# Moving four heads' state matmuls ahead of the inner matmuls in a chunked retention layer

**Trace summary.** One profiled execution on the slowest core, in us unless ns is written; L12 is line 12 of the kernel. 1 busy time (PEld: TensorE's weight loads), 2 busy tenths in 40 slices (PEclk: granted clock), 3 DMA queues, 4 the chain that ended last, 5 costly groups with the idle time before them and its releaser, 6 DMA issues.

```text
span 3110.7 us, 29009 instructions; the slowest of 8 cores (3086.7 to 3110.7 us)
## 1 busy us (share of the span) xinstructions
PE 1659.9 (53%) x8174; PEld 832.9 (27%) x8174; DVE 1232.0 (40%) x2293; ACT 648.9 (21%) x1196; POOL 207.0 (7%) x336
## 2 busy tenths in 40 slices
PE   0056556565655656655656465555665555643233
PEld 0022222323232323222232323232322223322121
DVE  1013426262625344352626262525345262624433
ACT  0012222212221222222221222121222222220000
POOL 0100000000000000000000000000000000000100
PEclk7576768686776877776878677787777776876555
DMA  7882354545353543434454545253453434433476
GB/s 131 107 217 96 101 176 142 176 142 176 118 175 107 162 156 115 172 109 159 142 176 142 176 135 175 93 177 137 132 173 109 167 116 149 142 122 102 139 255 208
DMA packets 156946, 459.24 MB, mean 148 GB/s; under 512 B 14197, under 2 KB 26486, under 8 KB 146294
## 3 DMA queue, kind: packets, MB, share of 16 engines
q1 hardware_dynamic: 110262, 277.02, 27.8%
q0 software_dynamic: 37312, 113.26, 13.7%
q10 hardware_dynamic: 9216, 67.11, 5.6%
HBM read 432.17 MB, written 58.72 MB: 158 GB/s over the span
## 4 chain that ended last, share of the span: by engine, by line
PE 35%; DVE 19%; DMA 16%; ACT 16%; issue 10%; POOL 2%; DVEq 1%; ACTq 1%; POOLq 0%; SPq 0%
DMA wp<-wproj_bf 7%; PE PA L572 6%; DMA wqkvg_bf<-wqkvg 4%; PE PA L506 4%; PE PB L506 4%; PE PA L759 3%; PE PC L382 3%; PE PB L759 3%; PE PC L572 3%; DMA outT<-out_sb 2%; ACT v_sb L582 2%; PE PD L572 2%; DVE gst L697 2%; DVE gst L694 2%; ACT gate_sb L582 2%
## 5 line engine op out<-in xcount | busy, mean ns | idle before, releaser
L572 PE MATMUL PA<-wnb,lnx_sb 128*128 128x512 bf16 x1024 | 337.5, 414 | 49.6 <-ACT v_sb L582 27.8
L371 DVE TENSOR_TENSOR ao_sb<-qs_sb 128x1024 bf16<-128x1024 bf16 x64 | 44.3, 692 | 776.1 <-ACT qs_sb L368 776.1
L572 PE MATMUL PC<-wnb,lnx_sb 128*128 128x512 bf16 x512 | 213.7, 417 | 237.6 <-ACT v_sb L582 212.0
L759 PE MATMUL PA<-ggT_sb,wp 128*128 128x256 bf16 x1024 | 237.5, 321 | 136.2 <-DMA wp<-wproj_bf 108.8
L506 PE MATMUL PA<-wnb,lnx_sb 128*128 128x512 bf16 x512 | 172.4, 421 | 166.9 <-DMA wnb<-wqkvg_bf 151.7
L759 PE MATMUL PB<-ggT_sb,wp 128*128 128x256 bf16 x1024 | 237.8, 321 | 24.8 <-ACT pe_sc L770 24.8
L572 PE MATMUL PD<-wnb,lnx_sb 128*128 128x512 bf16 x512 | 211.5, 413 | 14.8 <-ACT v_sb L582 6.6
L506 PE MATMUL PB<-wnb,lnx_sb 128*128 128x512 bf16 x512 | 167.9, 413 | 3.4 <-ACT qbf L517 3.4
L453 POOL DMA_DIRECT2D wnb<-wqkvg_bf x128 | 69.6, 544 | 1424.3 <-PE PB L506 960.8
L759 PEld LDWEIGHTS PA<-ggT_sb,wp 128*128 128x128 bf16 x1024 | 105.7, 113 | 201.7 <-issue 176.0
L572 PEld LDWEIGHTS PA<-wnb,lnx_sb 128*128 128x128 bf16 x1024 | 101.9, 104 | 199.0 <-issue 108.0
(11 more groups left out here) (216 smaller groups left out, 2702.7 us busy)
## 6 DMA issues: line engine op xcount, KB each, us to landing
wnb<-wqkvg_bf SPq DMA_DIRECT2D x256, 512.0 KB, 5.8
wp<-wproj_bf SPq DMA_DIRECT2D x256, 512.0 KB, 6.4
wnb<-wqkvg_bf POOLq DMA_DIRECT2D x128, 512.0 KB, 5.0
x<-xt ACTq DMA_DIRECT2D x16, 1024.0 KB, 4.8
tab<-tabs ACTq DMA_DIRECT2D x16, 1024.0 KB, 6.9
xp<-xp_sb ACTq DMA_DIRECT2D x16, 1024.0 KB, 8.1
x<-xp POOLq DMA_DIRECT2D x16, 1024.0 KB, 8.6
outT<-out_sb ACTq DMA_DIRECT2D x16, 1024.0 KB, 4.9
```

The source lines that it names most:

```text
L371: S.op("vector", lambda E, a=a, b=b: E.tensor_tensor(xsq_fl[:, a:b], xbf_fl[:, a:b], xbf_fl[:, a:b], ALU.mult), reads=[xbf_fl[:, a:b]], wr ...
L572: S.op("tensor", lambda E, m=m, k=k, P=P, wb=wb: E.matmul(P, lnx_sb[:, k, m * 128:(m + 1) * 128], wb[:, k % 4, :], start=(k == 0), stop=(k ...
L759: S.op("tensor", lambda E, vtp=vtp, sub=sub, vt=vt, f=f, P=P, fo=fo: E.matmul(P[:, fo:fo + C], wp_sb[vtp % 4][:, sub, f * 128:(f + 1) * 12 ...
```

**Starting point.**

| | before |
|---|---|
| time, median of 3 runs (us) | 3129.92 (3108.94 to 3152.51) |
| profiled execution: its time / span of its slowest core (us) | 3112.22 / 3110.7 |
| TensorE matmul busy | 1659.9 us, 53% |
| VectorE busy | 1232.0 us, 40% |
| ScalarE busy | 648.9 us, 21% |
| chain that ended last: PE / DVE / DMA / ACT / issue | 35% / 19% / 16% / 16% / 10% |

**Task.**

```python
h = layernorm(x)
qkv = h @ W_qkv                      # q, k: 1024 wide, v: 2048 wide
q, k = rotary(q), rotary(k)          # 8 heads: 128 (q, k), 256 (v)
ret = (q @ k.T) * 128 ** -0.5 * decay_mask
out = ret @ v                        # per head
normed = groupnorm(out)              # per token and head
x = x + (silu(h @ W_g) * normed) @ W_proj
x = x + ffn(layernorm(x))            # one of 8 experts for each sequence
```

**Modification.**

`kvstate` is split in its two matmuls (`kv_mms`) and its two VectorE instructions (`kv_upd`). The matmuls of heads 0 to 3 are put between the scores and the inner matmuls. Their updates follow the inner matmuls; then come the matmuls of heads 4 to 7, and then their updates. The instructions themselves are the same.

```diff
-        def kvstate(h):
+        def kv_mms(h):
             P = PC if h % 4 < 2 else PE_
             ko = (h % 2) * 256
             S.op("tensor", lambda E, h=h, ko=ko, P=P: E.matmul(
...
+        def kv_upd(h):
+            P = PC if h % 4 < 2 else PE_
+            ko = (h % 2) * 256
             S.op("vector", lambda E, h=h, ko=ko, P=P: E.tensor_tensor(
                 st_tmp[:], P[:, ko:ko + 256],
                 st_bf[:, h * 256:(h + 1) * 256], ALU.add),
...
         for h in range(HH):
             scores(h)
             sevac(h)
+        for h in range(4):
+            kv_mms(h)
         for h in range(HH):
             inner(h)
-        for h in range(HH):
-            kvstate(h)
+        for h in range(4):
+            kv_upd(h)
+        for h in range(4, HH):
+            kv_mms(h)
+        for h in range(4, HH):
+            kv_upd(h)
```

**Effect.** New time over old: 0.9754, so faster.

| | before | changed |
|---|---|---|
| time, median of 10 runs each (us) | 3113.2 (3104.07 to 3152.51) | 3040.24 (3021.2 to 3068.17) |
| ratio to before, 95% interval | | 0.9754 (0.9728 to 0.9779) |
| span of the slowest core in the profiled execution (us) | 3110.7 | 3057.6 |
| TensorE's waits for VectorE's reads at line 661 (us) | 81.3 | 39.5 |
| VectorE busy (us) | 1232.0 | 1230.1 |

The kernel became faster by 2.46%, which is 0.0246 * 3113.2 = 77 us. The ratio is taken over the nine runs on either side in which the chip was in the faster of two states that it shows (means 3037.5 and 3114.2 us); the medians of all ten lie 73 us apart. The same instructions run; VectorE is as busy as before. In the changed kernel L675 is VectorE's read of a state sum from PSUM (L671 before) and L680 its write of `st_bf` (L676 before).

A forecast was written before the change was run, and what follows sets the result against it. The prediction took TensorE and VectorE taking turns in the state stage as the bound; 50 us from an earlier projection plus 9 us of clock make 59 us, 3129.9 - 59 = 3071 us, range 3042 to 3103 us.

The forecast's parts named there:

- That the saved time reaches the end: After the state stage VectorE idles 9.09 us until the projection is evacuated, so an earlier projection moves the whole round forward.
- That the early matmuls are free: Eight state matmuls, some 1.7 us at half clock, fit into TensorE's 2.23 us wait for the last scores.
- The strongest way to be slower: Early matmuls wait for head 6's scores and push inner matmuls back 1.7 us, 16 times: 3157 us; slower by over 2%: 0.04.
- The stage, forecast 3.3 us shorter: State stage: projection starts near 1634.2 in place of 1637.49, after head 3's read; 15 times 3.3 is 50 us.
- The clock, forecast at 0.6 us a round: Projection after the state stage: a shorter stage may keep the clock up, 0.6 us on average, 9 us in sum.

**Why the direction was right and the size too small.**

**The main cause.** The kernel became 77 us faster (ratio 0.9754, 0.9728 to 0.9779) because TensorE no longer takes turns with VectorE in the state stage, where TensorE forms each head's new state sum and VectorE reads it from PSUM and updates the state. The stage follows the inner matmuls, which read the old state, and ends at the next chunk's first projection matmul. It took 7.98 us before and 3.77 us after, the mean of 8 cores and 15 rounds, and 15 * 4.21 is 63 us of the gain; most of the rest is the clock. Three experiments show it. With the matmuls of heads 0 to 3 put back behind the inner ones, but still together, 67 us of the 77 stayed (ratio 0.9784). With heads 0 to 3 early as in the change, but heads 4 to 7 each followed by its own update, no gain clear of noise stayed (ratio 0.9984, 0.9954 to 1.0014). With the waits of both orders filled by spare matmuls, so that both ran at full clock, the new order was still 0.0185 or 58 us ahead (0.9725 against 0.991).

The turns themselves come from the scheduler's waits, and not from the algorithm: an odd head's matmuls write one half of a PSUM tile and were made to wait for VectorE's read of the other half. Of VectorE's reads of the state sums, the data make a head's matmuls need only that of the head four before it, whose sum they overwrite. Whether exact waits, in the old order, would gain as much was not tried.

**That the saved time reaches the end: right.** The forecast argued that VectorE idles for 9.09 us until the projection is evacuated, so that the whole round moves forward with it. In the profiled executions the first projection matmuls of successive rounds lay 161.6 to 162.5 us apart on cores 0 to 3, the mean of each, where they lay 166.8 to 167.4 apart before: 5.0 us less. Stage, pass (the matmuls of the first projection pair) and inner matmuls together are 4.21 + 0.76 + 0.23 = 5.20 us shorter, and 15 times that is 78 us, against 77 measured. On cores 4 to 7 the round became only 4.2 us shorter (167.5 to 163.3). There the trace of the changed kernel has stretches with a granted clock of 0.81 (28 us of them from 1910.6 us on core 6), 8 to 11% of the time, and the trace of the kernel before has none; that this is the reason was not tried.

**That the early matmuls are free: right.** The eight matmuls of heads 0 to 3, which now stand ahead of the inner ones, run at half clock in the wait for the scores, which is 0.37 us long after them; the time from the last score matmul to the first inner one is 2.27 us, where it was 2.28. The strongest way to be slower, that they push the inner matmuls back and end at 3157 us, therefore didn't happen. What they are worth is small: kept together but put back, the kernel was 9 us slower by the ratios (0.9784 against 0.9754), and the intervals overlap.

**The stage, forecast 3.3 us shorter, measured 4.21: this is the step that failed, a term too small by 15 * 0.9 = 14 us.** The forecast let VectorE's first read start "perhaps 0.2 us sooner", behind the inner matmuls. It starts 9 us sooner: at 1608.92, with the inner matmuls ending at 1617.81. Reading the old state beside them is harmless; only the write of the new state must wait. So one read less stands in the chain, and the fourth read ends 2.99 us after the inner matmuls (mean of all rounds); the forecast had it end at 1633.6, 3.75 us after their end at 1629.85. Made to wait for the last inner matmul, this one read moved the end of the fourth to 3.50 us and lengthened the stage to 4.48 us (ratio 0.9808, 0.9754 to 0.9862, which alone would not decide). Of the other 0.25 us, 0.21 are three steps of VectorE from a write to the next read, each 0.07 us shorter than before. The choice of round added 0.34 us: the round that the forecast was read from has a stage of 7.64 us, and the mean of all is 7.98. Against that, the projection starts 0.78 us after the fourth read, and not 0.6.

**The clock, forecast at 0.6 us a round, measured 0.76 us in the pass and 0.23 us in the inner matmuls: right in kind, a little small.** Before the change none of 120 first projection passes (15 rounds on 8 cores) ran at full clock; after it 50 did. The inner matmuls gained because the early ones stand before them: they took 8.46 us before and 8.23 us after, their granted clock rose from 0.73 to 0.83, and with the early matmuls put back they took 8.47 us again. What the clock is worth by itself is seen in the old order with its waits filled by spare matmuls: 28 us (ratio 0.991). The Trainium skill, page "TensorE: Matmul & The Clock Gate", section "Part 1: The HAM clock gate (the "warmup" mystery)", says that "the default state is throttled, and activity releases the throttle"; the filled waits agree with it: the granted clock was 1.00 through the stage and the pass of the round looked at, where it was 0.87 and 0.77 in those of the kernel before.

The forecast of 3071 us and its range down to 3042 thus missed the measured 3040.24 on the low side. About half of the 31 us between them is not the change at all: the sum started from 3129.9 us, the median of three runs, and ten runs gave 3113.2. From there the same 59 us would have given 3054. The other part is the gain: 59 us were expected, and 73 came by the medians, 77 by the ratio. By the lengths in the traces the forecast was short by 5.20 - 3.9 = 1.3 us in each of 15 rounds, 19 us, of which 14 are the stage and the rest is the clock.

**What to carry to other kernels.**

When two engines share a small buffer and the program alternates produce and consume, count how many consumer steps the producer must see before it can leave, and not how long the consumer's chain is: here that count went from seven to four while VectorE did the same work. Put the produce steps of as many independent pieces together as the buffers hold, and split a read-then-write update, since the read may run long before the write is allowed. Look at each wait too, and ask whether the data need it or only the way the dependences are tracked. When sizing such a change, look for instructions that the new order lets run much earlier, take the stage's mean over all rounds instead of one round, and start the sum from more than three runs.

**What the runs showed of the hardware.**

- More work can be less time. The kernel with 17 spare matmuls a round in TensorE's waits was 0.9% faster than the same kernel without them (ratio 0.991, 0.9888 to 0.9933); its pass took 7.95 us in place of 9.66, and 118 of 120 passes ran at full clock, where none did without them.
- The clock reacts to small changes of a stage, and the length of the waits alone does not sort the cases. In the changed kernel, with waits of 1.14 and 1.37 us in the stage (means), 50 of 120 passes ran at full clock; with the early matmuls put back (1.25 and 1.45 us) 53 did; with head 0's read made to wait for the last inner matmul (1.67 and 1.21 us) none did, and that one read cost 0.71 us of stage and 0.72 us of pass. But in the changed kernel the 50 passes at full clock had the same waits before them, 2.54 us in all, as the 70 others, 2.53. What decides between them was not found.
- VectorE's steps were shorter where its read had one engine less to wait for, even with the signal long given. From the start of one head's write to the start of the next head's read it took 0.46 us where the scheduler wrote a wait on VectorE alone (1617.92 to 1618.38), and 0.53 us, with 0.17 us of idle time, where it wrote one on TensorE too (1620.89 to 1621.42), although that matmul had started 2 us earlier. It is so in all 120 rounds: 456 to 460 ns for the first three steps, 524 to 528 ns for the fourth, and never under 525 ns in the kernel before. That the extra wait causes it is argued from these rows and was not tried by itself.
